# Routed weights gathered as f32 and split for every tile, instead of split ahead by jobs

**Trace summary.** One profiled execution on the slowest core, in us unless ns is written; L12 is line 12 of the kernel. 1 busy time (PEld: TensorE's weight loads), 2 busy tenths in 40 slices (PEclk: granted clock), 3 DMA queues, 4 the chain that ended last, 5 costly groups with the idle time before them and its releaser, 6 DMA issues.

```text
span 2188.4 us, 38667 instructions; the slowest of 8 cores (2167.8 to 2188.4 us)
## 1 busy us (share of the span) xinstructions
PE 1984.8 (91%) x14426; PEld 1085.5 (50%) x14426; DVE 845.6 (39%) x1414; ACT 594.8 (27%) x1279; POOL 570.7 (26%) x425
## 2 busy tenths in 40 slices
PE   3968889888888898879899999999999999999997
PEld 1433444454454444424355565565565665665443
DVE  3234775676576448746023211112321111123332
ACT  2334434444444345512122211111221111122100
POOL 2545113112211245567512111111211111112220
PEclk9989999999999999989999999999999999999999
DMA  7699659847954986779863535354634453442797
GB/s 186 200 250 297 192 163 245 252 137 193 289 201 151 249 259 201 204 253 302 264 235 107 175 107 201 119 180 126 241 97 164 133 206 135 149 160 95 266 302 260
DMA packets 158136, 434.81 MB, mean 199 GB/s; under 512 B 56440, under 2 KB 56696, under 8 KB 155896
## 3 DMA queue, kind: packets, MB, share of 16 engines
q1 hardware_dynamic: 118064, 294.39, 44.0%
q0 software_dynamic: 39888, 137.94, 19.3%
HBM read 426.46 MB, written 135.79 MB: 257 GB/s over the span
## 4 chain that ended last, share of the span: by engine, by line
PE 62%; DMA 10%; DVE 9%; issue 6%; ACT 5%; SPq 4%; POOL 3%; DVEq 0%; ACTq 0%; POOLq 0%
PE p L701 20%; PE p L702 19%; PE p L703 19%; SPq L552 3%; ACT e_sb L1326 3%; DMA xs<-xrow 3%; PE p L799 2%; DVE phl L1033 2%; POOL wb L638 2%; DMA wb<-sblk 2%; DMA wsf<-wrd 2%; DMA wsf<-wblk 1%; DVE ats L1009 1%; DVE phl L1030 1%; DMA xa<-x_att 1%
## 5 line engine op out<-in xcount | busy, mean ns | idle before, releaser
L638 POOL TENSOR_TENSOR spl<-wsf,spl 128x1024 bf16<-128x1024 f32 x64 | 149.5, 2337 | 454.3 <-ACT spl L1253 453.9
L701 PE MATMUL p<-wb,hT 128*128 128x512 bf16 x512 | 198.0, 387 | 30.9 <-POOL wb L638 26.3
L701 PE MATMUL p<-xgT,rwu 128*128 128x128 bf16 x1248 | 211.0, 219 | 1.2 <-DVE xgT L1040 1.2
L703 PE MATMUL p<-xgT,rwu 128*128 128x128 bf16 x1248 | 211.0, 219 | 0.0
L702 PE MATMUL p<-xgT,rwu 128*128 128x128 bf16 x1248 | 211.0, 219 | 0.0
L701 PE MATMUL p<-xaT,wb 128*128 128x512 bf16 x512 | 200.9, 392 | 10.2 <-DVE vst L973 5.1
L702 PE MATMUL p<-xaT,wb 128*128 128x512 bf16 x512 | 200.0, 391 | 0.0
L703 PE MATMUL p<-xaT,wb 128*128 128x512 bf16 x512 | 199.4, 389 | 0.0
L702 PE MATMUL p<-wb,hT 128*128 128x512 bf16 x512 | 197.7, 386 | 0.0
L703 PE MATMUL p<-wb,hT 128*128 128x512 bf16 x512 | 197.5, 386 | 0.0
L701 PE MATMUL p<-xrT,wb 128*128 128x512 bf16 x512 | 197.1, 385 | 0.0
(11 more groups left out here) (184 smaller groups left out, 3807.6 us busy)
## 6 DMA issues: line engine op xcount, KB each, us to landing
wb<-sblk SPq DMA_DIRECT2D x192, 512.0 KB
wsf<-wblk SPq DMA_DIRECT2D x64, 512.0 KB, 8.6
sblk<-wb POOLq DMA_DIRECT2D x64, 512.0 KB, 8.0
ysc<-yst SPq DMA_DIRECT2D x39, 512.0 KB
wsf<-wru SPq DMA_DIRECT2D x32, 512.0 KB, 7.9
sru<-spl POOLq DMA_DIRECT2D x32, 512.0 KB, 8.6
wsf<-wrd SPq DMA_DIRECT2D x32, 512.0 KB, 7.8
srd<-spl POOLq DMA_DIRECT2D x32, 512.0 KB, 8.7
```

Of the source, the lines that this page charges most:

```text
L638: E.tensor_tensor(tile[:, o + 1024:o + 2048], wslot(q), tile[:, o:o + 1024], ALU.subtract).then_inc(g_lo, 1)
L701: E.matmul(dst, a_h, b_h, start=first, stop=False)
L703: return E.matmul(dst, a_l, b_h, start=False, stop=stop)
```

**Starting point.**

| what | before |
|---|---|
| time, median of 3 runs | 2194.14 us (2190.72 to 2207.55) |
| the profiled execution's own time | 2190.08 us |
| its span on the slowest core (core 1) | 2188.4 us |
| spans of the 8 cores | 2167.8 to 2188.4 us |
| mean granted TensorE clock of the cores | 0.967 to 0.974 |
| PE busy | 1984.8 us (91%) |
| DVE, ACT, POOL busy | 845.6, 594.8, 570.7 us |
| DMA packets, bytes | 158136, 434.81 MB |

**Task.**

```python
xn = layernorm(x)                       # x: (2, 8192, 1024)
qkv = xn @ w_qkv.T                      # 16 heads of 64
attn = softmax(q @ k.T * 64 ** -0.5)    # per token, between its 16 heads, no mixing of tokens
o = attn @ v
a = o @ w_proj.T + b_proj

s = sigmoid(xn @ gate_weight.T)         # 8 experts, the best 2 of one of two groups
idx, wts = grouped_top2(s + gate_bias)  # weights normed to a sum of 2.5
h = relu(xn @ up_weights[e].T) ** 2     # up: (8, 512, 1024), for the chosen experts
routed = sum(wts[e] * (h @ down_weights[e].T))   # down: (8, 1024, 512)
shared = relu(xn @ shared_up.T) ** 2 @ shared_down.T   # 2048 wide
out = x + a + routed + shared
```

**Modification.** The 64 jobs and the tensors `sru` and `srd` are gone. The routed weights lie in f32 in DRAM, with rows of 16 KB, and are gathered by the same indices and with the same skipping to two f32 buffers in SBUF: `rsu` in the place of `wsf`, which is free once the last block is split, and `rsd` in the place of `wb` slots 4 and 5 and of the router's scratch `rt`. For every tile, changed expert or not, ScalarE copies four quarters of `rsu` to `rwu` (SU) and four of `rsd` to `rwd` (SD); VectorE subtracts the up matrix's low quarters, and GpSimd the down matrix's. The gathers of tile i+2 are issued behind the splits of tile i+1. `wb` has six slots up to step 135 and four from then on; first-use blocks from step 24 on are split two half steps earlier; the routed tiles begin 6 half steps later (`HR0` 8 for 2) and end at the same half step. The host packs the routed weights in another order.

```diff
@@ -13,13 +13,13 @@
 EPS = 1e-5
 TC = 2048
 NT = 16
-NW = 4
+NW = 6
 NF = 4
 NA_STEPS = 96
 NM = 256
 NI = 39
 NSLOT = NI * 128
-HR0 = 2
+HR0 = 8
 HTAIL = 58

...
@@ -59,6 +59,16 @@
     return NA_STEPS + (m - NA_STEPS) % 40


+def wslot_of(m):
+
+    return m % NW if m < NA_STEPS + 40 else (m - NA_STEPS - 40) % 4
+
+
+SLOT = [wslot_of(m) for m in range(NM)]
+
+PREV = [max([x for x in range(m) if SLOT[x] == SLOT[m]], default=-1) for m in range(NM)]
+
+
 def ln_sequence():
     seq = [("A", t) for t in range(4)]
...
@@ -93,9 +103,7 @@

     for m in range(3, NM):
         if first_use(m):
-            put(max(2 * (m - 2), 0), ("W", m))
-    for n in range(64):
-        put(16 + (31 * n) // 8, ("J", n))
+            put(max(2 * (m - 2), 0) if m < 24 else 2 * (m - 3), ("W", m))

     for c in range(4):
...
@@ -150,7 +158,12 @@
     put(ho + 30, ("RM",))
     put(ho + 31, ("RT3",))
     put(ho + 33, ("G", 0), ("G", 1))
-    put(ho + 38, ("GU", 0), ("GD", 0))
+    put(ho + 46, ("GU", 0))
+    put(ho + 50, ("GD", 0))
+    put(ho + 52, ("SU", 0, 0), ("SU", 0, 1))
+    put(ho + 53, ("SU", 0, 2), ("SU", 0, 3), ("GU", 1))
+    put(ho + 57, ("SD", 0, 0), ("SD", 0, 1))
+    put(ho + 58, ("SD", 0, 2), ("SD", 0, 3), ("GD", 1))

     hr = 2 * NA_STEPS + 80
...
@@ -161,11 +174,17 @@
         if i + 2 < NI:
             put(b + 3, ("G", i + 2))
         if i + 1 < NI:
-            put(b + 3, ("GU", i + 1))
+            put(b + 3, ("SU", i + 1, 0), ("SU", i + 1, 1))
+            put(b + 4, ("SU", i + 1, 2), ("SU", i + 1, 3))
+        if i + 2 < NI:
+            put(b + 4, ("GU", i + 2))
         put(b + 4, ("D", i))
         put(b + 5, ("YE", i))
         if i + 1 < NI:
-            put(b + 5, ("GD", i + 1))
+            put(b + 5, ("SD", i + 1, 0), ("SD", i + 1, 1))
+            put(b + 6, ("SD", i + 1, 2), ("SD", i + 1, 3))
+        if i + 2 < NI:
+            put(b + 6, ("GD", i + 2))
     hc = hr + 240 - HTAIL + 4
     for k in range(16):
...
@@ -216,8 +235,8 @@
     x_att = din("x_att", [TC, 1024])
     x_res = din("x_res", [TC, 1024])
     wblk = din("wblk", [64, 128, 1024])
-    wru = din("wru", [8, 4, 128, 1024])
-    wrd = din("wrd", [8, 4, 128, 1024])
+    wru = din("wru", [1024, 4096])
+    wrd = din("wrd", [1024, 4096])
     cpk = din("cpk", [128, 192])
     cfl = din("cfl", [128, 232])
...
@@ -273,9 +290,17 @@
         widx = at("widx", region(160), 40, I32)
         ids = at("ids", region(160), 40, I32)

-        wsf = at("wsf", region(NF * 4096), NF * 1024, F32)
-        wb = at("wb", region(NW * 4096), NW * 2048, BF16)
-        spl = at("spl", region(8192), 4096, BF16)
+        rf = region(NF * 4096)
+        wsf = at("wsf", rf, NF * 1024, F32)
+        rsu = at("rsu", rf, 4096, F32)
+        rw = region(NW * 4096)
+        wb = at("wb", rw, NW * 2048, BF16)
+
+        r5 = region(8192)
+        assert r5 == rw + 24576
+        vst = at("vst", r5, 4096, BF16)
+        rt = at("rt", r5, 2048, F32)
+        rsd = at("rsd", rw + 16384, 4096, F32)

         r1 = region(32768)
...
@@ -509,19 +514,20 @@
             E.dma_start(out=qk.bitcast(F32)[64:72, :], in_=maskw).then_inc(s_mask, 16)
             for tok in ORDER:
                 kind = tok[0]
-                if kind in ("W", "J"):
+                if kind == "W":
                     q = PLACE[tok]
                     if q + NF - 1 < len(ITEMS):
                         f32_load(q + NF - 1)
                 elif kind == "M":
-                    m = tok[1] + NW - 1
-                    if tok[2] == 0 and m < NM and not first_use(m):
-                        E.wait_ge(t_w, m - NW + 1)
+
+                    m = PREV.index(tok[1] - 1) if tok[2] == 0 and tok[1] and tok[1] - 1 in PREV else NM
+                    if m < NM and not first_use(m):
+                        E.wait_ge(t_w, PREV[m] + 1)
                         block_stored(E, first_step(m))
-                        if first_use(m - NW):
-                            block_stored(E, m - NW)
-                        E.dma_start(out=wb[:, 2048 * (m % NW):2048 * (m % NW) + 2048],
-                                    in_=sblk[step_block(m)]).then_inc(s_w[m % NW], 16)
+                        if first_use(PREV[m]):
+                            block_stored(E, PREV[m])
+                        E.dma_start(out=wb[:, 2048 * SLOT[m]:2048 * SLOT[m] + 2048],
+                                    in_=sblk[step_block(m)]).then_inc(s_w[SLOT[m]], 16)
                 elif kind == "LNc":
                     if tok[1] + 2 < 32:
...
@@ -631,19 +637,20 @@
             rows_max = E.to_reg(1023)
             for tok in ORDER:
                 kind = tok[0]
-                if kind in ("W", "J"):
-                    q = PLACE[tok]
-                    tile, o = item_tile(tok)
+                if kind == "W":
+                    m, q = tok[1], PLACE[tok]
+                    o = 2048 * SLOT[m]
                     E.wait_ge(a_hi, q + 1)
-                    E.tensor_tensor(tile[:, o + 1024:o + 2048], wslot(q), tile[:, o:o + 1024],
+                    E.tensor_tensor(wb[:, o + 1024:o + 2048], wslot(q), wb[:, o:o + 1024],
                                     ALU.subtract).then_inc(g_lo, 1)
                     E.wait_ge(g_lo, q + 1)
-                    if kind == "W":
-                        E.dma_start(out=sblk[step_block(tok[1])], in_=tile[:, o:o + 2048]).then_inc(
-                            s_ws[tok[1] % NW], 16)
-                    else:
-                        E.dma_start(out=job_dst(tok[1]), in_=tile[:, o:o + 2048].rearrange(
-                            "p (l f) -> p l f", l=2)).then_inc(s_st[tok[1] % 2], 16)
+                    E.dma_start(out=sblk[step_block(m)], in_=wb[:, o:o + 2048]).then_inc(s_ws[SLOT[m]], 16)
+                elif kind == "SD":
+                    n = 4 * tok[1] + tok[2]
+                    o = 1024 * tok[2]
+                    E.wait_ge(a_sd, n + 1)
+                    E.tensor_tensor(rwd[:, 4096 + o:5120 + o], rsd[:, o:o + 1024], rwd[:, o:o + 1024],
+                                    ALU.subtract).then_inc(g_sd, 1)
                 elif kind == "XBB":
                     t = tok[1]
...
@@ -665,18 +672,21 @@
                 elif kind in ("GU", "GD"):
                     i = tok[1]
                     E.wait_ge(v_id, 1)
-                    if i == 0:
-                        E.wait_ge(t_s, 64)
-                        stored(E, 62)
-                        stored(E, 63)
                     if kind == "GU":
                         if i:
-                            E.wait_ge(t_u, i)
-                        dst, src, s = rwu, sru, s_gu
+                            E.wait_ge(v_su, 4 * i)
+                        else:
+                            E.wait_ge(g_lo, len(ITEMS))
+                        dst, src, s = rsu, wru, s_gu
                     else:
                         if i:
-                            E.wait_ge(t_d, 2 * i)
-                        dst, src, s = rwd, srd, s_gd
+                            E.wait_ge(g_sd, 4 * i)
+                        else:
+                            E.wait_ge(t_w, NA_STEPS + 40)
+                            for m in range(NA_STEPS + 40 - NW, NA_STEPS + 40):
+                                if SLOT[m] >= 4:
+                                    block_stored(E, m)
+                        dst, src, s = rsd, wrd, s_gd
                     off = bass.IndirectOffsetOnAxis(ap=widx[:, i:i + 1], axis=0)
                     E.indirect_dma_start(out=dst[:], out_offset=None, in_=src, in_offset=off,
...
@@ -856,7 +866,7 @@
             def routed_up(i):
                 wait7(E, B7[("X", i, 1)][0])
                 wait7(E, B7[("X", i, 0)][0])
-                E.wait_ge(s_gu, 16 * (i + 1))
+                E.wait_ge(v_su, 4 * i + 4)
                 if i:
                     E.wait_ge(a_rt, i)
...
@@ -869,7 +879,7 @@
                 mm.then_inc(t_u, 1)

             def routed_down(i):
-                E.wait_ge(s_gd, 16 * (i + 1))
+                E.wait_ge(g_sd, 4 * i + 4)
                 E.wait_ge(v_rl, i + 1)
                 for hf in range(2):
...
@@ -1205,6 +1215,11 @@
                     if tok[2] == 1:
                         i = tok[1]
                         bank7(tok, xgT[:, 2048 * (i % 2) + 1024:2048 * (i % 2) + 2048], p7b[:])
+                elif kind == "SU":
+                    n = 4 * tok[1] + tok[2]
+                    o = 1024 * tok[2]
+                    E.wait_ge(a_su, n + 1)
+                    E.tensor_sub(rwu[:, 4096 + o:5120 + o], rsu[:, o:o + 1024], rwu[:, o:o + 1024]).then_inc(v_su, 1)
                 elif kind == "U":
                     i = tok[1]
...
@@ -1240,17 +1255,13 @@
         @block.scalar
         def _(E):
             def split_hi(x):
-                q = PLACE[x]
-                tile, o = item_tile(x)
+                m, q = x[1], PLACE[x]
                 E.wait_ge(s_f[q % NF], 16 * (q // NF + 1))
-                if x[0] == "J":
-                    if x[1] >= 2:
```

(58 more changed lines are left out.)

**Forecast.** The prediction took TensorE as the limit from 1200 us on, with waits ahead of that. From 2194 us it took 20 for first-use blocks and 18 for row blocks and pts, added 3 lost: 2159 us, range 2136 to 2188.

**Outcome.** The kernel now needs 4.0% less time.

| what | before | after |
|---|---|---|
| time, median (4 runs each beside each other) | 2193.9 us | 2108.06 us |
| ratio after to before, 95% interval | | 0.9601 (0.9556 to 0.9646) |
| span of the profiled execution, core 1 (the slowest in both) | 2188.4 us | 2104.0 us |
| mean granted TensorE clock of the cores | 0.967 to 0.974 | 0.981 to 0.985 |
| PE busy, with 14426 matmuls in both | 1984.8 us | 1960.2 us |

The kernel is 4.0% faster, about 86 us. The span of core 1 is 84.4 us shorter: 59.8 us of it are time in which TensorE was not busy, and 24.6 us are the same matmuls done in less time, since fewer of them ran at the lower of the clock's two levels (2.4 and 1.2 GHz): the mean granted clock of core 1 rose from 0.969 to 0.984.

The account below looks back on a forecast made before the run.

Parts of the forecast that it names:

- Of the 87.3 us for row blocks and pts another 18 us: Before 1200 us: of TensorE's 87.3 us of waits for row blocks and DVE's pts, 18 us come back.
- The sum: Whole kernel: 2194 - 20 - 18 + 3 = 2159 us.
- 20 of the 26.3 us back: Shared stage's first-use blocks: 20 of TensorE's 26.3 us waiting for GpSimd's low halves return; ten removed jobs sit there.
- the six slots and the earlier splits: First-use blocks of the shared stage: they help there too, within the 20 us counted back.
- TensorE stays full in the routed tiles, with about 3 us lost: Routed tiles: TensorE stays full; about 3 us lost at first tile and expert changes, gather and split coming in sequence.
- The chain that the prediction added up to 10.5 us: Each routed tile: longest chain, one copy and four GpSimd subtractions, takes 10.5 us and has some 18 us.
- The way to the other side: Routed tiles: ScalarE's in-order copies delay evacuations, 1.5 us in each of 39 tiles, 58 us; about 2214 us; slower: 0.07.

**Why the direction was right and the size wrong.**

The prediction was 2159 us, range 2136 to 2188, and the kernel took 2108.06 us: a gain of 86 us where 35 were forecast.

**The main cause.** The 64 split jobs, each a load, a ScalarE copy, a GpSimd subtraction and a store, cost about 93 us ahead of the routed tiles: with them put back into the changed kernel it took 1.0038 of the time before, without them 0.960 to 0.962. They cost in two ways of like size. First, each job's GpSimd subtraction of 2.12 us or more held up VectorE instructions that read two SBUF tensors, and these are links of the attention chain: with this subtraction whole and the rest of each job cut to a small part, the kernel took 0.9855 of the time before, about 53 us more than without jobs, and the same 796 VectorE instructions of the attention stage took 430.3 us instead of 393.9. Secondly, each job's two transfers of 512 KB delayed the stores of the row blocks (the normalized token rows that TensorE transposes), which landed in 10 to 11 us instead of 5 to 6: with the transfers whole, GpSimd's subtraction cut to 16 of 1024 columns and ScalarE out of the jobs, it took 0.9897, about 62 us more than without jobs. The two figures add to 115 us, more than the 93. Waits that partly cover one another would do that, and so would a cost of the jobs' bare waits and issues that is in both figures; the runs do not tell these apart. The Trainium skill, page "SBUF — State Buffer", section "Who interferes with whom", states the first in general: "A DVE instruction with two SBUF inputs contends with a GpSimd instruction that reads SBUF", by an exclusive lock on a shared pair of ports for which the order of issue decides who blocks. The trace agrees for a single GpSimd instruction: a product of 0.69 us took 2.46 us beside one of 2.12 us, and an instruction that reads PSUM and one SBUF tensor took its usual 0.69 us beside another. Beside a run of them it does not hold that the order of issue decides: a VectorE product that began ahead of four of five such instructions ended behind them all, after 9.20 us.

**"Of the 87.3 us for row blocks and pts another 18 us."** This is the step that failed. The 87.3 us were TensorE's waits for the row blocks (45.5 us) and for `pts`, the transposed attention weights that VectorE copies out of PSUM (41.8 us). They gave 56.0 us back (41.8 to 26.5 for `pts`, 45.5 to 4.8 for ScalarE's part of the rows), 55.1 of them ahead of the shared stage, against 3.6 us more of waits for VectorE's part of the rows. On core 1 the shared stage began at 727.9 instead of 796.7 us, 68.8 us earlier: some 56 us less of TensorE standing and 12.9 us from its clock. The prediction gave no reason for the 18 us. It listed the GpSimd subtraction and the 67 MB as removed, but put no price on the first for VectorE, nor on the second for the row stores.

**The clock.** The sum counted waits alone. TensorE was busy 24.6 us less with the same 14426 matmuls, 0.41 us for each of the 59.8 us of standing that went: 12.9 us up to the shared stage, 6.5 and 5.6 in the two stretches of the first use of the shared blocks. The granted clock of the first of these was 0.94 before and is 0.97 after. From 130 to 200 us of the span it was 0.85 before, and is 0.95 after; 28.2 us of waits for row blocks lay between 60 and 210 us before. This term was missing from the sum.

**"20 of the 26.3 us back" in the first use of the shared blocks.** The waits for GpSimd's `wb` did fall, from 26.3 to 3.3 us, but the sum of this stage was too small. From the start of the shared stage to the first product of its down matrix 17.5 us were gained, where only 5.0 of the 26.3 us had stood, and 12.8 us more up to the second chunk: 30.3 us in all, 12.1 of them from the clock. A wait of 10.9 us for VectorE's add to `xb` took part of the place of the old waits. And the six slots and the earlier splits, to which the prediction gave a share, had none that can be seen: with four slots and the old places the kernel took 2097 and 2103 us, 0.962 of the time before.

**"TensorE stays full in the routed tiles, with about 3 us lost."** TensorE did stay nearly full, but the loss was larger and its cause another. With the jobs back the kernel took 8 us (4 to 12) more than the kernel before, and on core 1 of the changed kernel the stretch with the routed tiles took 1096.8 us for 1082.1, 14.7 us more, 13.4 of it standing. TensorE never waited for the gathered and split weights, from which the 3 us were forecast. The longest wait, 7.3 us up to 1897 us, came where four down subtractions and the bias add of GpSimd ran on end and a VectorE product of 0.68 us took 9.20. The same wait of 7.3 us, behind the same product of 9.20 us, stands in the trace of each of the six other kernels with the new routed part. So the conflict that the change took from the attention stage it put into the routed tiles, where it costs far less. (The chain that the prediction added up to 10.5 us is 10.4; nothing hangs on it.)

**The way to the other side** (1.5 us lost in each of 39 tiles by ScalarE's order) did not come about: the two stretches from 1200 to 1600 us show TensorE busy 198.88 and 200.00 of 200 us, with ScalarE at 90 and 107.

**What to carry to other kernels.**

Work that an off-path engine does "for nothing" is to be priced by what it shares: for a GpSimd instruction, count the VectorE instructions with two SBUF inputs that lie beside it in the chain that TensorE waits for, and move it to a stage where that chain has slack. Preparation that is loaded, split and stored ahead is worth looking at again when its transfers fall in the stage whose stores are waited for; here 67 MB less, at the price of some 305, 186 and 335 us of work on three engines that were mostly idle there, gave 4%. When waits go, add to them what TensorE gets back in clock, read from the busy time of the same matmuls.

**What was not expected of the hardware.**

- A VectorE instruction beside a run of GpSimd instructions is not slowed but stands until the run ends, even between them: 9.20 us for 0.68. It began at 1886.35 us, while the first of five GpSimd instructions ran that followed without a pause from 1884.34 to 1894.99, so ahead of the other four, and ended 0.56 us behind the last of them. The six other kernels with the new routed part show the same product at the same place with 9.20 us, beside the same five instructions. A second product of this kind took 11.94 us from 1073.30 us on in the changed kernel, beside five more.
- 64 ScalarE copies of 1.04 us in the order of the attention stage cost nothing that can be seen: 0.9829 (0.9803 to 0.9856) with them and 0.9855 (0.9837 to 0.9873) without, GpSimd's subtractions being whole in both.
- Two causes that cost 53 and 62 us when each was left nearly alone cost 93 us together.
